# A two-layer graph network on one core: one stored array between the layers, the norm kept in PSUM, and its steps moved within the periods

**Profile.** How to read it: one execution, slowest core, us unless ns; L and a number is a source line. 1 busy time by engine, 2 the same in 40 slices (tenths; PEclk the granted TensorE clock), 3 DMA queues, 4 the chain that set the end, 5 groups by cost and what they waited for, 6 DMA issues and landing times.

```text
span 2136.5 us, 31292 instructions
## 1 busy us (share of the span) xinstructions
PE 1881.2 (88%) x6248; PEld 1013.7 (47%) x6249; DVE 1420.9 (67%) x2996; ACT 1132.4 (53%) x2152; POOL 1569.1 (73%) x1632
## 2 busy tenths in 40 slices
PE   4999999899999999999938898898888988988987
PEld 2555555555555555555514444444444444444443
DVE  5777777777777777777645666566566665665654
ACT  2555555555555555555425555555555555555554
POOL 6777777777777777777547777777777777777773
PEclk9999999999999999999969999999999999999999
DMA  8888888888888888888657777877878777777774
GB/s 260 271 256 253 257 253 261 252 251 259 250 261 256 251 251 253 260 248 258 195 167 226 249 247 241 251 239 244 246 244 249 247 243 248 242 246 247 244 248 140
DMA packets 225577, 521.48 MB, mean 244 GB/s; under 512 B 83921, under 2 KB 83921, under 8 KB 225162
## 3 DMA queue, kind: packets, MB, share of 16 engines
q0 software_dynamic: 129360, 424.14, 64.4%
q1 hardware_dynamic: 96186, 97.05, 14.8%
HBM read 482.66 MB, written 38.40 MB: 244 GB/s over the span
## 4 chain that ended last, share of the span: by engine, by line
DMA 23%; POOL 22%; PE 19%; issue 13%; DVE 11%; ACT 10%; POOLq 1%; SPq 0%; ACTq 0%; DVEq 0%
POOL rows L353 22%; DMA rows<-h,wsrc 11%; DMA rows<-x,wsrc 10%; DVE low L722 10%; ACT high L538 9%; PE psH L479 8%; PE psA L470 4%; PE psA L474 3%; PE psA L471 3%; POOLq L395 1%; DMA xr<-x 1%; PE psA L456 1%; DVE psH L767 0%; ACT squares L560 0%; DMA cst<-consts 0%
## 5 line engine op out<-in xcount | busy, mean ns | idle before, releaser
L722 DVE TENSOR_TENSOR low<-rows,high 128x512 fp32r<-128x512 f32 x1200 | 827.0, 692 | 645.7 <-ACT high L538 635.7
L538 ACT ACTIVATE high<-rows 128x512 fp32r<-128x512 f32 x1200 | 753.8, 629 | 937.1 <-DMA rows<-h,wsrc 458.8
L353 POOL DMA_INDIRECT rows<-h,wsrc x808 | 773.7, 958 | 282.2 <-issue 162.8
L353 POOL DMA_INDIRECT rows<-x,wsrc x808 | 793.2, 982 | 252.5 <-issue 174.7
L470 PE MATMUL psA<-high,hot 128*125 128x512 f32 x1200 | 648.6, 541 | 120.0 <-DVE low L722 101.3
L471 PE MATMUL psA<-low,hot 128*125 128x512 f32 x1200 | 477.7, 398 | 0.0
L474 PE MATMUL psA<-rows,hot 128*125 128x512 f32 x800 | 429.0, 618 | 0.0
L470 PEld LDWEIGHTS psA<-high,hot 128*125 128x125 f32 x1200 | 224.8, 187 | 423.2 <-DVE low L722 219.8
L479 PE MATMUL psH<-w,xT 128*125 128x512 f32 x800 | 408.1, 592 | 0.7 <-issue 0.7
L479 PE MATMUL psH<-w,aT 128*125 128x512 f32 x800 | 407.5, 592 | 0.0
L459 PE MATMUL psC<-ones,hot 128*125 128x2 f32 x800 | 305.6, 382 | 69.0 <-DVE low L722 66.6
(11 more groups left out here) (83 smaller groups left out, 780.0 us busy)
## 6 DMA issues: line engine op xcount, KB each, us to landing
rows<-x,wsrc POOLq DMA_INDIRECT x808, 6.0
rows<-h,wsrc POOLq DMA_INDIRECT x808, 6.0
xT<-xcol SPq DMA_DIRECT2D x50, 250.0 KB, 4.7
xs<-x SPq DMA_DIRECT2D x50, 250.0 KB
x<-x1o SPq DMA_DIRECT2D x50, 250.0 KB
h<-h1o SPq DMA_DIRECT2D x50, 250.0 KB
xs<-h SPq DMA_DIRECT2D x50, 250.0 KB
xr<-x SPq DMA_DIRECT2D x50, 250.0 KB
```

The lines of the kernel that those rows point to most:

```text
L353: pool.indirect_dma_start(rows[:, c, :], None, table[L], bass.IndirectOffsetOnAxis(ap=wsrc[:, column:column + 1], axis=0), engine_sem=s_de ...
L538: act.activation(high[:, i % PARTS, :], rows[:, c, :], ACT.Copy).then_inc(s_high, 1)
L722: v.tensor_tensor(low[:, i % PARTS, :], rows[:, c, :], high[:, i % PARTS, :].bitcast(F32), ALU.subtract).then_inc(s_low, 1)
```

**Starting point.**

| | before |
|---|---|
| time, median of 3 runs | 2139.4 us (2138.89 to 2140.64) |
| profiled execution, its own time | 2138.35 us |
| its span in the trace | 2136.5 us |
| busy share of the span: PE, DVE, ACT, POOL | 88%, 67%, 53%, 73% |
| HBM read, written | 482.66 MB, 38.40 MB |
| mean rate | 244 GB/s |

**Task.**

```python
# layer 0
agg = segment_sum(x[src], dst) / max(cnt, 1)
h = x @ w_self.T + agg @ w_neigh.T + bias
h = relu((h - mean(h)) * rsqrt(var(h) + 1e-5) * gamma0 + beta0)
x = layernorm(x + h)
# layer 1
h = layernorm(x) * gamma1 + beta1
mean = segment_sum(h[src], dst) / max(cnt, 1)
x = layernorm(x + relu(mean @ W_l.T + b_l + h @ W_r.T) + x)
```

**Change tried.** Layer 0 stores only z1, the normed row without gamma and beta, scaled so that it serves layer 1's aggregation and products. The factor that leads back to the features is kept per node in `nodes` and applied when layer 1 reads the tile's own rows. Gamma goes into layer 1's weights once, in place, between the layers; beta's products become a constant row, one part of it added only where a node has edges. All passes of the norm write back into `psH` instead of SBUF arrays. The first part of a tile's norm moves into its dense period, the products go two to a chunk, and other chunks are taken whole.

```diff
-WHOLE = (1, 5, 9, 13, TAIL)
+WHOLE = (0, 2, 4, 14, TAIL)
-HOT_AT = (13, 1, 5, 9)
-KEY_AT = 12
+HOT_AT = (14, 1, 6, 10)
+KEY_AT = 13
-C_OWNT, C_OWNC, C_OWN = 0, 5, 6
-C_RC, C_MEAN, C_MEANT, C_MEANC, C_MEANP = 5, 7, 9, 12, 12
...
-C_HB, C_DEV0, C_HG, C_HA, C_U, C_HS, C_DEV1, C_SHIFT, C_X1, C_H1 = 2, 4, 5, 7, 8, 9, 10, 12, 15, 15
+C_OWNT, C_OWNC, C_OWN = 0, 2, (5, 6)
+C_CNT, C_RCP, C_AGG, C_AGGT, C_AGGC, C_MEAN = 3, 3, 5, 5, 8, (8, 9)
+C_XR2, C_HB, C_DEV0, C_HG = 11, 12, 14, 15
+C_HA, C_U, C_DEV1, C_SHIFT, C_KEEP, C_Z = 0, 2, 4, 5, 6, 7
...
@@ sync: rows of layer 1, stores
-                    if L == 1:
-                        sp.dma_start(xr[0:PN, k, :], x1[bass.ds(t * PN, PN), :]).then_inc(s_xs[k], 16)
...
-                    sp.dma_start((x1 if L == 0 else out)[bass.ds(t * PN, PN), :], x1o[0:PN, k, :]).then_inc(s_stx[k], 16)
-                    if L == 0:
-                        hold(sp, s_h1, t + 1, s_tick)
-                        sp.dma_start(h1[bass.ds(t * PN, PN), :], h1o[0:PN, k, :]).then_inc(s_sth[k], 16)
+                    sp.dma_start((z1 if L == 0 else out)[bass.ds(t * PN, PN), :], zo[0:PN, k, :]).then_inc(s_st[k], 16)
@@ tensor
+                    if c in C_OWN:
...
+                            wait(pe, s_z, n - 1)
...
+                        for q in range(2):
+                            product(n, k, xT, 0, 2 * C_OWN.index(c) + q)
...
+                if L == 1:
+                    pe.wait_ge(s_w[1], 16)
+                    pe.wait_ge(s_cols, 16)
+                    pe.wait_ge(s_cnt, NT)
+                    for b in range(2):
+                        for q in range(KC):
+                            m = pe.matmul(psC[0:PN, b, :], col[:, 1, q:q + 1].to_broadcast([128, PN]), w[:, 1, 1 - b, q, :],
+                                          start=(q == 0), stop=(q == KC - 1))
+                    m.then_inc(s_fix, 1)
@@ scalar
+                    if c == C_XR2 and L == 1:
...
+                        act.activation(xr2[0:PN, k, :], xs[0:PN, k, :], ACT.Copy,
+                                       scale=node[0:PN, k, 2:3]).then_inc(s_xr2, 1)
...
+                        act.activation(zo[0:PN, k, :], psH[0:PN, k, :], ACT.Identity, bias=shift[0:PN, :],
+                                       scale=rstd1[0:PN, 0:1]).then_inc(s_z, 1)
+                if L == 1:
+                    act.wait_ge(s_fix, 1)
+                    for b in range(2):
+                        for q in range(KC):
+                            act.activation(w[:, 1, b, q, :], w[:, 1, b, q, :], ACT.Copy,
+                                           scale=col[:, 0, q:q + 1]).then_inc(s_fold, 1)
@@ scalar and vector: order within a chunk
+                        if norms:
+                            norm_step(t - 2, k, j - 1, c)
                         if dense:
-                            dense_step(t - 1, 1 - k, c)
-                        if norms and chunks:
-                            norm_step(t - 2, k, j - 1, c)
-                    for c in range(MAIN):
-                        if norms and not chunks:
-                            norm_step(t - 2, k, j - 1, c)
+                            dense_step(t - 1, 1 - k, jp, c)
@@ vector: layer 1's constant, in place of the one add of the bias
+                            v.scalar_tensor_tensor(out=held, in0=bconst[0:PN, 0, :], scalar=node[0:PN, k, 1:2], in1=held,
+                                                   op0=ALU.mult, op1=ALU.add).then_inc(s_hg, 1)
...
+                            v.tensor_tensor(held, held, bconst[0:PN, 1, :], ALU.add).then_inc(s_ha, 1)
...
-                        v.scalar_tensor_tensor(out=hs[0:PN, :], in0=u[0:PN, :], scalar=nmean[0:PN, 1:2],
-                                               in1=vec[0:PN, 3, :], op0=ALU.add, op1=ALU.mult).then_inc(s_hs, 1)
...
-                        v.scalar_tensor_tensor(out=h1o[0:PN, k, :], in0=hs[0:PN, :], scalar=scale1[0:PN, :],
-                                               in1=vec[0:PN, 4, :], op0=ALU.mult, op1=ALU.add).then_inc(s_h1, 1)
```

More of the change, by code:

```diff
@@ L59 @@
 C_EPS = C_DUMP + 1
-C_ALL = C_EPS + 1
+C_EPS2 = C_EPS + 1
+C_ALL = C_EPS2 + 1
 def constants(np):
@@ L75, in constants @@
     c[:, C_EPS] = EPS
+    c[:, C_EPS2] = EPS * EPS
     return c
@@ L119, in last_in_slot, with build @@
     return (n - 1) * MAIN + SPLIT[last] + 1
-def build(nc, x, xcol, src, dst, wT, vecs, consts, out, h1, x1, sums):
+def build(nc, x, xcol, src, dst, wT, vecs, cols, consts, out, z1, sums):
     with ExitStack() as ctx:
@@ L135, in build @@
         w = sb("w", [128, 2, 2, KC, D])
-        vec = sb("vec", [128, 6, D])
+        vec = sb("vec", [128, 4, D])
+        col = sb("col", [128, 2, KC])
+        bconst = sb("bconst", [128, 2, D])
         ident = cst[:, C_ID:C_ID + 128]
@@ L176, in build @@
         xs = sb("xs", [128, 2, D])
-        xr = sb("xr", [128, 2, D])
         xT = sb("xT", [128, 2, KC, 128])
@@ L182, in build @@
         cntm = sb("cntm", [128, 2])
[L183 to L186, removed]
+        node = sb("node", [128, 2, 3])
+        nodes = sb("nodes", [128, NT * 3])
         squares = sb("squares", [128, D])
@@ L192, in build @@
         spread = sb("spread", [128, 2])
-        sd = sb("sd", [128, 2])
-        rstd = sb("rstd", [128, 2])
+        sd0 = sb("sd0", [128, 1])
+        rstd0 = sb("rstd0", [128, 1])
+        sd1 = sb("sd1", [128, 2])
+        rstd1 = sb("rstd1", [128, 2])
         shift = sb("shift", [128, 1])
[L196 to L201, removed]
+        zo = sb("zo", [128, 2, D])
         gi = sb("gi", [125, 2], I32)
@@ L230, in build @@
         s_xt, s_xT, s_xc = sem("s_xt"), sem("s_xT"), [sem(f"s_xc{k}") for k in range(2)]
-        s_cnt, s_rc, s_rca = sem("s_cnt"), sem("s_rc"), sem("s_rca")
+        s_cnt, s_rc, s_node, s_back, s_nodes = sem("s_cnt"), sem("s_rc"), sem("s_node"), sem("s_back"), sem("s_nodes")
+        s_cols, s_fix, s_fold, s_bconst = sem("s_cols"), sem("s_fix"), sem("s_fold"), sem("s_bconst")
         s_agg, s_at, s_aT = sem("s_agg"), sem("s_at"), sem("s_aT")
@@ L234, in build @@
         s_h = sem("s_h")
-        s_hb, s_hg, s_ha, s_u, s_hs, s_x1, s_h1, s_xr2 = [sem("s_" + n) for n in ("hb", "hg", "ha", "u", "hs", "x1", "h1", "xr2")]
+        s_hb, s_hg, s_ha, s_u, s_z, s_xr2 = [sem("s_" + n) for n in ("hb", "hg", "ha", "u", "z", "xr2")]
         s_nmean, s_spread, s_sd, s_rstd = [[sem(f"s_{n}_{b}") for b in range(2)] for n in ("nmean", "spread", "sd", "rstd")]
-        s_shift, s_var1, s_sd1, s_rstd1, s_scale1 = [sem("s_" + n) for n in ("shift", "var1", "sd1", "rstd1", "scale1")]
-        s_stx = [sem(f"s_stx{k}") for k in range(2)]
-        s_sth = [sem(f"s_sth{k}") for k in range(2)]
+        s_shift = sem("s_shift")
+        s_st = [sem(f"s_st{k}") for k in range(2)]
         s_base, s_extz, s_zero, s_gi, s_gr, s_gf, s_gd, s_same, s_gs, s_gnew, s_gto, s_gout, s_gone = [
@@ L246, in build @@
         block = ctx.enter_context(nc.Block())
-        table = [x, h1]
+        table = [x, z1]
         T = NT
@@ L279, in load_weights @@
                 if L == 0:
-                    sp.dma_start(vec[:, :, :], vecs.rearrange("p (v d) -> p v d", v=6)).then_inc(s_vec, 16)
+                    sp.dma_start(vec[:, :, :], vecs.rearrange("p (v d) -> p v d", v=4)).then_inc(s_vec, 16)
+                    sp.dma_start(col[:, :, :], cols.rearrange("p (v q) -> p v q", v=2)).then_inc(s_cols, 16)
             sp.wait_ge(s_flag, 1)
@@ L285, in load_rows @@
                 def load_rows(t, k, j):
-                    hold(sp, s_u, t + L * T - 1, s_tick)
                     if L == 0:
+                        hold(sp, s_u, t - 1, s_tick)
                         hold(sp, s_h, t - 1, s_tick)
@@ L290, in load_rows @@
                     else:
+                        hold(sp, s_xr2, t - 1, s_tick)
                         hold(sp, s_xt, t - 1, s_tick)
                     sp.dma_start(xs[0:PN, k, :], table[L][bass.ds(t * PN, PN), :]).then_inc(s_xs[k], 16)
-                    if L == 1:
-                        sp.dma_start(xr[0:PN, k, :], x1[bass.ds(t * PN, PN), :]).then_inc(s_xs[k], 16)
                 def tile(t, k, j):
@@ L304, in store @@
                 def store(t, k, j):
-                    hold(sp, s_x1, t + L * T + 1, s_tick)
-                    sp.dma_start((x1 if L == 0 else out)[bass.ds(t * PN, PN), :], x1o[0:PN, k, :]).then_inc(s_stx[k], 16)
-                    if L == 0:
-                        hold(sp, s_h1, t + 1, s_tick)
-                        sp.dma_start(h1[bass.ds(t * PN, PN), :], h1o[0:PN, k, :]).then_inc(s_sth[k], 16)
+                    hold(sp, s_z, t + L * T + 1, s_tick)
+                    sp.dma_start((z1 if L == 0 else out)[bass.ds(t * PN, PN), :], zo[0:PN, k, :]).then_inc(s_st[k], 16)
                 if L == 1:
                     for k in range(2):
-                        sp.wait_ge(s_sth[k], 16 * (NT // 2))
-                        sp.wait_ge(s_stx[k], 16 * (NT // 2))
+                        sp.wait_ge(s_st[k], 16 * (NT // 2))
                 with sp.If(flag):
```

(191 more changed lines are left out.)

22 lines of the change are left out of this document (removed).

**Predicted.** GpSimd's gathers of source rows were taken to bound both layers; 2139.4 us less 10 (fewer transfers beside the gathers) less 5 (the seam between the layers) gave 2124 us, range 2110 to 2136.

**Outcome.** New time over old: 1.0069, so slower.

| | before | after |
|---|---|---|
| time, median | 2139.14 us (4 runs) | 2153.95 us (2153.29 to 2154.55, 4 runs) |
| ratio to before | 1 | 1.0069, 95% interval 1.0052 to 1.0087 |
| profiled execution, its span | 2138.35, 2136.5 us | 2153.81, 2151.9 us |
| HBM read, written | 482.66, 38.40 MB | 469.34, 25.60 MB |
| VectorE instructions, busy | 2996, 1420.9 us | 2948, 1398.7 us |

The kernel moves 26 MB less, VectorE does less, and the time is 0.7% longer. These are the costliest groups of the page after, beside the earlier trace rows: name, count | busy, mean ns of one | idle before and what ended it. Line 346 is the gather, line 763 layer 1's first pass over the products (the constant row), line 558 ScalarE's copy of the tile's own transposed rows.

A forecast was written before the change was run, and what follows sets the result against it.

The forecast's parts named there:

- GpSimd's gathers set the pace: Both layers: GpSimd's gathers bound the time; in layer 1, 808 gathers at 958 ns plus 0.3 us make 1016 us.
- off the path as long as rows come free in time: Both layers: gathers stay as many and as large, so lighter VectorE and ScalarE and the new places change no time.
- seam between the layers: Between layers 0 and 1: earlier norm, no h1 pass, one store instead of two; about 5 us earlier.
- 256 KB transfers beside them: Gathers in both layers: transfers lengthen them; layer 0 loses one of four, layer 1 one of three, saving 7 + 3 = 10 us.
- Folding gamma into layer 1's weights: Between the layers: falls into the wait for layer 1's first rows; no separate size given.
- The end of layer 1: End of layer 1: one pass more and the earlier norm cancel.
- The way to the other side: TensorE's two products per chunk free rows late: 0.3 us per tile, 30 us, some 2154 us; slower by over 0.2%: 0.05.

**Why the prediction was wrong.**

The prediction gave 2124 us (2110 to 2136), faster; the kernel took 2153.95 us, 0.7% slower than before.

**Main cause.** In layer 1 GpSimd issues the gathers of source rows back to back, and they set the pace. A gather that starts while VectorE runs the subtraction `low = rows - high` (one per split chunk, both inputs in SBUF) is longer by most of what is left of it, up to 0.5 us. The change put two steps of layer 1 so early that in-order engines stood for TensorE: VectorE 1.4 us per tile for the products, ScalarE, which makes `high`, 2.2 us for the transposed rows. The subtractions behind them came late, onto the starts of gathers: 117 of 808 were lengthened instead of 37, and 89 of the 117, with 25 us, start under the subtractions right behind these two steps. The gathers' mean rose from 958 to 986 ns, and 808 times 28 ns is the 22.9 us that layer 1 grew. With only these two steps moved two chunks later the kernel took 2123.66 us, 30 us less, and the mean fell to 947 ns. With the subtraction's second input taken from PSUM, at the same place in the program, it took 2108.67 us and no gather of layer 1 was longer than 962 ns.

**That GpSimd's gathers set the pace: right.** The gaps between them are 0.30 us in both kernels, layer 1's idle sum is 245.9 us in both, and gathers and gaps together (796.6 + 245.9) are the whole 1042.5 us of layer 1.

**That the lighter VectorE and ScalarE and the new places are off the path as long as rows come free in time: wrong, the step that failed.** Rows did come free in time: in neither kernel did a gather, after the first 40 us and apart from the seam between the layers, wait longer than the usual 0.3 us. But VectorE acts on the path in another way, by when its subtraction runs. The new places cost 23 us without a single wait of GpSimd on the record; it stands in the duration of the gathers.

**That the excess of the gathers' mean over their median comes from the 256 KB transfers beside them, and fewer of these give 10 us: wrong.** With one transfer of three gone, layer 1's excess (busy time less 808 times 946 ns) rose from 9 to 32 us; with one of four gone, layer 0's fell from 29 to 27. With the subtraction's second input in PSUM and all transfers running, the excess was nil in both layers of the changed kernel. The spread of 946 to 1446 ns was given a cause that no row tied to it; the records of the other engines at the starts of the long gathers name it, in the trace of the kernel before already.

**The seam between the layers (last gather of layer 0 to first of layer 1, with the last tile's norm and store in it), about 5 us shorter: right.** It became 4.4 us shorter: the last tile's norm begins 18.8 us after the last gather instead of 21.6, the norm itself takes 0.3 us less, and the store lands in 4.57 us instead of 5.89. Folding gamma into layer 1's weights (ScalarE, 5.0 us from 1074.98) was over by 1079.97, before the first gather at 1081.02. The norm's first pass and the folding in the timeline after, and then the end of the chain of waits:

```profile
1067.67 0.70 DVE L757 CUSTOM_DVE_ANT_0 psH<-psH,vec 125x512 f32<-125x512 f32 x1 [6.24 <-PE psH L472]
...
1074.98 4.99 ACT L599 ACTIVATE w<-w,col 128x512 f32<-128x512 f32 x8
```

```profile
1074.31 0.79 ACT zo L592
1075.11 4.57 DMA z<-zo
```

The end of layer 1, where the prediction let two effects cancel, became 1.3 us shorter.

**The way to the other side, TensorE's bunched products that free rows late: not what happened.** That its price, some 2154 us, is the time measured is chance: GpSimd's waits did not grow. Late rows show only when the subtraction takes its second input from PSUM and layer 0's gathers are 27 us faster, as 10.5 us of added gaps in layer 0; whether the products cause them was not tried. With that same edit the kernel before took 2104.58 us, and the changed one 2108.67: freed of the collisions the change is some 4 us slower, not faster.

**Open.** Layer 0 holds 27 to 29 us of lengthened gathers before and after, behind other steps and in the kernel before also under another pass with SBUF inputs alone; what its new places alone are worth was not tried.

**What to carry to other kernels.**

An engine whose records show no waits can still be slowed by its neighbour: where one instruction of a group has a fixed shape and its duration spreads (946 to 1446 ns here), look at what the other engines run at the start of the long ones before giving the spread a cause. In a loop paced by GpSimd's gathers, where VectorE's two-input SBUF passes fall in the cadence can weigh more than how many there are: place a step that reads TensorE's result only where that result is ready, since an in-order wait of 1.4 us moves every pass behind it. Here one input in PSUM took the pass out of this conflict altogether.

**What the runs showed of the hardware.**

A TENSOR_TENSOR of 0.69 us on VectorE with both inputs in SBUF, running when a GpSimd indirect gather starts, lengthens this gather by what is left of it less about 0.13 us. The same pass with one input in PSUM lengthens none, with 148 gathers of layer 1 starting under it in that run and all of them within 942 to 962 ns. `low` starting after the gather did no harm either: in layer 1 of the changed kernel 448 gathers, in which it starts 0.1 us or more after their own start, took 945 ns in the mean and 950 at most.
